# Attention steps with their small products in front, and steps that match the columns of W_base

### What does this kernel compute?

```python
x = x + xattn(layernorm(x), ctx)           # softmax(x ctx^T) ctx, 25088 keys
x = x + attn(layernorm(x), Wq, bq, Wk, bk, Wv, bv)
x = x + ffn(layernorm(x), W_base, b_base, W_gate, A, B)

# attn: q, k, v = projections (DH = 64, 32 heads, 8 key heads repeated 4 times)
scores = einsum('bsdh,bseh->bsde', q, k) / sqrt(DH)
out = einsum('bsde,bseh->bsdh', softmax(scores), v)

# ffn: experts E = 8, rank 16, top 2
result = einsum('bnd,od->bno', x, W_base) + b_base
route_w = top-2 weights of softmax(x W_gate^T), renormalised
h = einsum('bnd,erd->bner', x, A)
result + einsum('bner,eor->bno', h * route_w, B)
```

### What does the change do?

On TensorE a step now does scores, transposes and rows_out first, one behind the other, and then all its chunks. The chunks of a step come from a table: steps of 3, 4 or 2 chunks, so that chunks 16, 32 and 48, which open columns, are each the first chunk of a step. ScalarE and VectorE copy a finished column (keep_base) before the cast and the rest of chunk w instead of after it. ScalarE drains the transposes before the first cast of a step instead of after it, and VectorE's att_norm(0) of step 9 stands ahead of the step's rests.

```diff
--- before.py
+++ after.py
@@ -95,9 +95,9 @@
     BASE_W = FB * DC
     ALL_W = BASE_W + FB * PC
     PRE_W = DC
-    STEP_W = 3
+    W_AT = STEP_CHUNKS
     MORE_W = BASE_W + RING_CH
-    assert OCT * STEP_W == BASE_W - PRE_W
+    assert len(W_AT) == OCT + 1 and W_AT[0] == PRE_W and W_AT[OCT] == BASE_W
 
     def by_pool(w):
         return w < BASE_W and w % 4 == 3
@@ -924,12 +924,18 @@
                     if j == 1:
                         last.then_inc(plain_drained, 1)
 
+            def keep_then_hi(w):
+
+                if (w - RING_CH) % DC == DC - 1:
+                    keep_base((w - RING_CH) // DC)
+                hi_base(w)
+
             def exponent(o):
                 act.wait_ge(att_shifted, o + 1)
                 act.activation(att_e[:, o % 2, :], att_e[:, o % 2, :], ACT.Exp, scale=SCALE).then_inc(att_exped, 1)
 
             for w in range(RING_CH, PRE_W + RING_CH):
-                hi_base(w)
+                keep_then_hi(w)
                 k = w - RING_CH
                 if k in A_AFTER:
                     for g in A_AFTER[k]:
@@ -947,22 +953,12 @@
                     act.wait_ge(v_zeroed, 3)
                     for g in V_AFTER[k]:
                         v_group(g)
-            keep_base(0)
             exponent(0)
 
             def b_group(k):
                 plain_group(H_B + k, b_t[:, 4 * k * P:(4 * k + 4) * P].rearrange("p (a m) -> p a m", a=4))
 
-            def hi_then_keep(w):
-
-                hi_base(w)
-                if (w - RING_CH) % DC == DC - 1:
-                    keep_base((w - RING_CH) // DC)
-
             for o in range(OCT + 1):
-                w = PRE_W + RING_CH + STEP_W * o
-                if o < OCT:
-                    hi_then_keep(w)
                 if o >= 1:
                     if o - 1 >= 4:
                         act.wait_ge(att_out, o - 4)
@@ -970,11 +966,12 @@
                     if o == B_STEP:
                         for k in range(DC // 4):
                             b_group(k)
-                if 1 <= o < OCT:
-                    exponent(o)
                 if o < OCT:
-                    for k in range(1, STEP_W):
-                        hi_then_keep(w + k)
+                    keep_then_hi(W_AT[o] + RING_CH)
+                    if o >= 1:
+                        exponent(o)
+                    for w in range(W_AT[o] + 1, W_AT[o + 1]):
+                        keep_then_hi(w + RING_CH)
             act.activation(warm[:, 0:1], ones[:, 0:1], ACT.Sqrt)
             for w in range(MORE_W, MORE_W + RING_CH):
                 hi_base(w)
@@ -1320,9 +1317,15 @@
                                   att_max[:, o % 2, :].unsqueeze(2).broadcast_to([P, 8, DH]),
                                   ALU.subtract).then_inc(att_shifted, 1)
 
-            for w in range(RING_CH, PRE_W + RING_CH):
+            def keep_then_lo(w):
+
+                if (w - RING_CH) % DC == DC - 1:
+                    keep_base((w - RING_CH) // DC)
                 if not by_pool(w):
                     lo_base(w)
+
+            for w in range(RING_CH, PRE_W + RING_CH):
+                keep_then_lo(w)
                 k = w - RING_CH
                 if k in A_AFTER:
                     for g in A_AFTER[k]:
@@ -1359,14 +1361,10 @@
             for o in range(OCT):
                 if o >= 2:
                     shifted(o)
-                w = PRE_W + RING_CH + STEP_W * o
-                for k in range(STEP_W):
-                    if not by_pool(w + k):
-                        lo_base(w + k)
-                    if (w - RING_CH + k) % DC == DC - 1:
-                        keep_base((w - RING_CH + k) // DC)
                 if o == 9:
                     att_norm(0)
+                for w in range(W_AT[o], W_AT[o + 1]):
+                    keep_then_lo(w + RING_CH)
                 if o in SUM_AT:
                     if o == SUM_AT[0]:
                         dve.wait_ge(plain_done, H_B + DC // 4)
@@ -1736,12 +1734,9 @@
                         last.then_inc(router_done, 1)
 
             for o in range(OCT + 2):
-                w = PRE_W + STEP_W * o
                 if 2 <= o < OCT:
                     pe.wait_ge(att_shifted, o - 1)
                     pair_scores(o)
-                if o < OCT:
-                    base_chunk(w)
                 if 1 <= o <= OCT:
                     pe.wait_ge(att_exped, o)
                     plain_group(h_att(o - 1), [att_e[:, (o - 1) % 2, a * P:(a + 1) * P] for a in range(4)])
@@ -1749,12 +1744,11 @@
                         pe.wait_ge(b_loaded, 16 * EXPERTS)
                         for k in range(DC // 4):
                             plain_group(H_B + k, [b_nat[:, 4 * k + a, :] for a in range(4)])
-                if o < OCT:
-                    base_chunk(w + 1)
                 if o >= 2:
                     rows_out(o - 2)
                 if o < OCT:
-                    base_chunk(w + 2)
+                    for w in range(W_AT[o], W_AT[o + 1]):
+                        base_chunk(w)
                 if o == OCT:
                     router_chunks(0, 4)
             router_chunks(4, 8)
@@ -1819,6 +1813,7 @@
 GATE_AFTER = 5
 SUM_AFTER = 6
 GSUM_AFTER = 7
+STEP_CHUNKS = (16, 19, 22, 25, 28, 32, 35, 38, 41, 44, 48, 51, 54, 57, 60, 62, 64)
 V_AFTER = {9: (0, 1), 11: (2, 3)}
 TURN_AFTER = {(0, 8): 0, (0, 12): 1, (0, 16): 2, (1, 4): 3, (1, 14): 4}
 BIAS_AFTER = {22 + 4 * i: i for i in range(8)}
```

### What does the profiler show before the change?

How to read it: one execution, slowest core, us unless ns; L and a number is a source line. 1 busy time by engine, 2 the same in 40 slices (tenths; PEclk the granted TensorE clock), 3 DMA queues, 4 the chain that set the end, 5 groups by cost and what they waited for, 6 DMA issues and landing times. The chain is left out here.

```text
span 2478.9 us, 36112 instructions
## 1 busy us (share of the span) xinstructions
PE 2444.7 (99%) x11446; PEld 2013.8 (81%) x11446; DVE 1966.2 (79%) x2706; ACT 1098.5 (44%) x1577; POOL 1412.2 (57%) x1052
## 2 busy tenths in 40 slices
PE   6999999999999999999999999999999999999999
PEld 5888888888888888888888888888888888877777
DVE  8888788787888888888888888888888888874456
ACT  4444444444444444444444444444444444433543
POOL 2766666666665655655566565556556555651541
PEclk9999999999999999999999999999999999999999
DMA  9988878888789888889888988888888898789642
GB/s 231 257 221 213 233 203 230 218 208 230 205 231 230 213 204 219 217 220 217 209 220 206 226 217 203 219 223 210 215 217 220 214 216 215 201 187 189 173 119 90
DMA packets 434167, 519.80 MB, mean 210 GB/s; under 512 B 66886, under 2 KB 308550, under 8 KB 431688
## 3 DMA queue, kind: packets, MB, share of 16 engines
q1 hardware_dynamic: 424136, 477.23, 79.0%
q0 software_dynamic: 9984, 41.95, 5.2%
HBM read 488.71 MB, written 30.41 MB: 209 GB/s over the span
## 5 line engine op out<-in xcount | busy, mean ns | idle before, releaser
L621 POOL TENSOR_TENSOR nat_lo<-raw,nat_hi 128x512 fp32r<-128x512 f32 x784 | 1171.0, 1524 | 862.7 <-ACT nat_hi L781 829.7
L1085 DVE TENSOR_TENSOR ch_lo<-tr,ch_hi 128x512 fp32r<-128x512 f32 x784 | 762.6, 973 | 295.5 <-ACT ch_hi L770 291.7
L770 ACT CAST ch_hi<-tr 128x512 fp32r<-128x512 f32 x784 | 481.3, 621 | 797.7 <-PE ps L1493 777.3
L1491 PE MATMUL ps<-ch_hi,xt_hi 128*128 128x512 f32 x1696 | 671.7, 396 | 9.3 <-DVE ch_lo L1085 5.1
L1493 PE MATMUL ps<-ch_hi,xt_lo 128*128 128x512 f32 x1696 | 662.1, 390 | 0.0
L1492 PE MATMUL ps<-ch_lo,xt_hi 128*128 128x512 f32 x1696 | 661.5, 390 | 0.0
L1491 PE MATMUL ps<-nat_hi,pt_hi 128*128 128x512 f32 x1568 | 610.4, 389 | 0.0
L1493 PE MATMUL ps<-nat_hi,pt_lo 128*128 128x512 f32 x1568 | 610.3, 389 | 0.0
L1492 PE MATMUL ps<-nat_lo,pt_hi 128*128 128x512 f32 x1568 | 610.0, 389 | 0.0
L1081 DVE STREAM_TRANSPOSE tr<-quart 128x512 f32<-128x512 f32 x784 | 547.5, 699 | 2.4 <-DMA quart<-in_ctx_dram 2.2
L781 ACT CAST nat_hi<-raw 128x2048 fp32r<-128x2048 f32 x196 | 374.4, 1910 | 207.5 <-PE ps L1493 186.2
(11 more groups left out here) (202 smaller groups left out, 1387.0 us busy)
## 6 DMA issues: line engine op xcount, KB each, us to landing
quart<-in_ctx_dram SPq DMA_DIRECT2D x392, 512.0 KB, 8.4
raw<-in_ctx_dram SPq DMA_DIRECT2D x196, 1024.0 KB, 8.2
wq_in<-in_L_attn_Wq_dram POOLq DMA_DIRECT2D x16, 1024.0 KB, 6.3
win<-in_L_ffn_W_base_dram SPq DMA_DIRECT2D x64, 256.0 KB, 6.8
tr<-wt_dram POOLq DMA_DIRECT2D x64, 256.0 KB, 3.6
wt_dram<-stage SPq DMA_DIRECT2D x32, 256.0 KB, 5.6
wt_dram<-stage_b SPq DMA_DIRECT2D x32, 256.0 KB, 10.3
wq_dram<-wq_out POOLq DMA_DIRECT2D x16, 256.0 KB, 2.3
```

The source lines that it names most:

```text
L621: last = pool.tensor_tensor(nat_lo[:, j, t], raw[:, j % 2, t], nat_hi[:, j, t].bitcast(F32), ALU.subtract)
L770: act.copy(ch_hi[:, c % RING_CH, :], tr[:, c % RING_TR, :]).then_inc(chunk_hi, 1)
L1085: dve.tensor_tensor(ch_lo[:, c % RING_CH, :], tr[:, c % RING_TR, :], ch_hi[:, c % RING_CH, :].bitcast(F32), ALU.subtract).then_inc(chunk_s ...
L1491: pe.matmul(out_, a_hi, b_hi, start=start, stop=False)
```

### How fast was the old version?

| what | before |
|---|---|
| time, median of 3 | 2474.45 us (2474.32 to 2477.35) |
| the profiled execution, its own time | 2480.7 us |
| its span | 2478.9 us |
| TensorE busy | 2444.7 us (99%) |
| VectorE busy | 1966.2 us (79%) |
| ScalarE busy | 1098.5 us (44%) |
| GpSimd busy | 1412.2 us (57%) |
| mean DMA rate | 210 GB/s |

### What did the forecast say?

The prediction took TensorE to set the pace through the attention steps. Its terms, 4.0 + 1.1 - 0.4 = 4.7 us, taken from 2474.45 us gave 2469.8 us, range 2467.0 to 2473.5.

### Did it help?

About level: a run takes 0.24% less time than it did.

| what | before | after |
|---|---|---|
| time, median of 10 | 2474.08 us (2469.80 to 2479.13) | 2468.31 us (2465.36 to 2470.38) |
| ratio of the times | | 0.9976, 95% interval 0.9966 to 0.9986 |
| the profiled execution, its own time | 2480.7 us | 2470.24 us |
| its span | 2478.9 us | 2468.4 us |
| TensorE busy | 2444.7 us | 2439.6 us (99%) |

The change makes the kernel 5.8 us faster in these medians, and the interval goes from 3.5 to 8.4 us. The two profiled executions lie 10.5 us apart, more than the medians, so before anything is explained the spans are cut at events that both have: the start of the first scores, the first product of the router, the first transpose of oc_nat, the end.

A forecast was written before the change was run, and what follows sets the result against it.

The forecast's parts named there:

- waits at the column starts: TensorE's waits for the copy to base_x at the end of each output column: 3.8 us on ScalarE, 0.2 us on VectorE.
- grouping: In the attention steps, one return from transposes to large products saved per step: 0.07 us in some fifteen steps, about 1.1 us.
- 0.4 us lost: In the last two steps, of two chunks, transposes of the last exponents may come 0.1 to 0.5 us early; 0.4 subtracted.
- the chunk after next: At column ends, the copy to base_x was said to stand behind this chunk's cast; single waits 1.05 and 1.36 us.
- All 4.0 us as won: At the column ends, the whole 4.0 us of TensorE's waits for the copy to base_x was counted as gain.
- everything behind the steps follows TensorE: Behind the attention steps, all work was said to follow TensorE, so the full 4.7 us lies on the path.
- one more fall to half speed: Low load from grouped small products: 10 us at half clock costs some 5 us; slower by over 0.2% given 0.08.

### Why was the prediction right, and where it was off?

The forecast was 2469.8 us against 2474.45 us, as the sum of 4.0 us of waits at the column starts, 1.1 us from grouping and 0.4 us lost; measured were 2468.31 against 2474.08 us, a ratio of 0.9976 (0.9966 to 0.9986), so 5.8 us. The traces account for 4.5 us of these. The main cause is that TensorE no longer waits for the copy of a finished column. The rest lies within the interval of the medians (3.5 to 8.4 us), and part of it is likely the clock.

**The main cause, the waits at the column starts, held.** In the kernel before TensorE waited 1.05, 1.00 and 1.36 us for the copy of a finished column at chunks 16, 32 and 48, and 0.34 us in front of the router's products. Its rows at chunk 32 and at the router's two banks:

```profile
2353.57 0.47 PE L1491 MATMUL ps<-ch_hi,xt_hi 128*128 128x512 f32 x1 [1.00 <-ACT base_x L896]
...
2423.89 0.33 PE L1491 MATMUL ps<-ag_hi,xt_hi 128*128 128x136 f32 x1 [0.34 <-ACT base_x L896]
...
2424.70 0.33 PE L1491 MATMUL ps<-ag_hi,xt_hi 128*128 128x136 f32 x1 [0.25 <-DVE base_x L1291]
```

After the change 0.12 us of this are left. By idle time that is 3.6 of the 4.90 us by which the attention steps became shorter (104.83 to 99.93 us; 104.97 to 99.95 us in a second pair of profiles). Idle time understates it: from scores to scores the steps with the waits at chunks 32 and 48 took 7.33 and 7.48 us where 6.10 us is usual, so 1.2 and 1.4 us, and read that way all four waits come to about 4.0 us. With the early copy alone the steps took 102.43 us; with the small products grouped and the columns at the starts of steps, but the late copy, 101.03 us. Where the waits were left in place and only the small products grouped, the steps took 104.59 us and the time did not move (ratio 1.0004). The forecast named the cast in front of the copy as that of the chunk after next. It is that of the fourth chunk after the column's last, which reuses its place in the ring and so had to wait (1.49 us) until TensorE was done with the column; that is what made the copy late.

**The grouping was sized well, but it pays only beside the rest.** Forecast were 0.07 us in each of some fifteen steps. A step of three chunks fell from 6.10 us in the trace of before, by its scores,

```profile
2343.86 0.59 PE L1668 MATMUL ps<-k_t,q_t 48*64 48x64 bf16 x16
...
2349.96 0.59 PE L1668 MATMUL ps<-k_t,q_t 48*64 48x64 bf16 x16
```

to 6.02 us, 0.08 us in each of fourteen steps. Done alone it made the waits at chunks 32 and 48 longer, from 1.00 and 1.36 us to 1.44 us each, and netted 0.24 us.

**"All 4.0 us as won" and "everything behind the steps follows TensorE" were too simple.** Of the 4.0 us, 0.34 and 0.25 us are waits for the last column's two banks at the router's products, and there a new wait took over. The router's stretch, from its first product to the transposes of oc_nat, took 11.48 us before, in a profile without a fall of the clock, and 11.87 us after. TensorE now waits at the transposes of o_norm, in front of which it had no idle time before. The chain of waits of the kernel after (start us, us, what) shows who holds it:

```profile
2418.71 3.58 DMA tr<-wp_dram
2422.31 0.63 ACT more_hi L888
2422.96 0.69 DVE more_lo L1279
2424.13 0.61 DVE o_norm L1358 x2
2424.79 1.09 PE ps L1757 x8
```

VectorE normalises only after it has made the last rest of the summed weights, which waits for a cast and that for a load of 3.58 us. This wait, 0.66 us in TensorE's timeline, gives back 0.4 us net. From the last product of 512 columns to the first transpose of o_norm it took 8.35 us before (the second profile) and 8.43 us after, so at the router nothing was won at all: one wait was exchanged for another. With the early copy alone, in the old order of the steps, it took 8.02 us. The term of the forecast's losses that was named instead, transposes that wait for the last exponents in the steps of two chunks (0.1 to 0.5 us), measured at most 0.08 us: from the last large product to these transposes it is 0.31 us from start to start, where 0.23 us is usual. That the loss came out at the forecast's 0.4 us is luck: it is another wait in another place.

Steps and router's stretch together give 4.90 - 0.39 = 4.5 us. The medians of all executions that came with their clock, 68 of before and 21 of after, differ by as much (2473.20 and 2468.73 us), but they mix chips: on the one chip where both are known to have run the medians differ by 3.0 us (2472.51 and 2469.51 us, 21 and 11 executions). Medians bear out the direction and the rough size, not the last microsecond.

**The clock worked the other way than feared.** The forecast's way to the slow side was one more fall to half speed, since grouping makes stretches of low load. None of the eight profiles shows a fall inside the steps: in the kernel after the granted clock was 1.00 from 2325 to 2425 us, also where the transposes of B joined the other small products. What moved is the router's stretch. In one profile of before its products were granted 0.51 for 10 us (us, busy and instructions of TensorE, its weight loads, VectorE, ScalarE, GpSimd, granted clock, DMA share, GB/s):

```profile
2416.00:2424.00 8.00, 7.66 (x77) 5.81 (x77) 4.08 (x7) 4.24 (x8) 2.52 (x5) 1.00 0.44 130
2424.00:2426.00 2.00, 1.75 (x15) 1.61 (x15) 0.64 (x1) 1.97 (x4) 0.54 (x1) 1.00 0.40 137
2426.00:2436.00 10.00, 10.00 (x61) 9.83 (x59) 3.76 (x8) 2.61 (x7) 2.15 (x4) 0.51 0.39 123
```

The stretch took 16.25 us there and 11.48 us in a second profile of the same kernel without the fall, so one fall costs 4.8 us. Ahead of it TensorE had waited 0.34 and 0.25 us for the last column's two banks, and its products had only 136 columns. The four profiles of kernels with the late copy (before twice, the late copy put back alone, the grouping alone) have this fall twice, the four with the early copy, which don't wait there, never. Over single executions a mean clock of 0.996 or less occurred in 18 of 90 with the late copy (13 of 68 of before, 2 of 11 with the small products grouped and the columns at the starts of steps but the late copy, 3 of 11 with the grouping alone) and in none of 43 with the early copy (21 of after, 11 with the early copy alone, 11 with the early copy and equal steps). The low executions take the means of before and after 5.4 us apart (2474.06 and 2468.69 us), where the medians differ by 4.5 us.

That the order of the copy keeps the clock up is not shown. By chip the counts are 16 of 69 against none of 11 on the first and 2 of 21 against none of 22 on the second (the chip of ten executions of after is not on record), and either alone could be chance. The mean clock also counts falls anywhere in the span. The first profile of before (0.996) had, besides the long fall, three short ones ahead of the steps (0.91 over 20 us each); the profile of the grouping alone had the long fall at a mean clock of 0.998, and none of the 18 has a trace. That the two waits ahead of the router bring the fall about is open too. Two profiles had both waits and no fall (before the second time, and the late copy put back alone). The kernels with the early copy sit idle for 0.37 to 0.73 us at the transposes of o_norm in the same stretch and had none either. The Trainium skill, in "TensorE: Matmul & The Clock Gate", section "A second HAM failure mode: psum-queue depth-cycling", describes a kernel whose TensorE idles briefly between groups of products, by which its clock swings between its two levels. The rows here leave open whether that is at work: two short idles stood ahead of both long falls, and the same two stood in two profiles without one.

### What carries over to other kernels?

Where one engine sets the pace, look for the copies that hand a PSUM bank back to it, and put them ahead of whatever that engine needs only some chunks later; small independent products belong between the last product of a bank and its next first one. Two measures that cover the same wait don't add up (here, on top of the grouping, 3.4 and 3.6 us alone, 4.7 us together), and grouping that takes the small products away from that place costs about what it saves. Before counting a wait as won, look at what the same engine waits for next: the 0.6 us at the router only moved to the next wait. When two profiles differ by more than the medians, cut the spans at common events and compare the granted clock in each part before explaining anything.

### What did the runs show of the hardware?

The granted clock of TensorE fell to half in a stretch where it was busy for 11.75 of 12 us (2424 to 2436 us of before, clock 0.59 on average), with products of 136 columns, and was back at 1.00 near 2436 us; another execution of the same program had no fall there. The same trace has 0.50 from 2242 to 2244 us, in a stretch (2236 to 2258 us) in which TensorE was busy throughout. A busy TensorE is thus no guarantee of full clock.

The entry into a group of small products is not the same for all. Four transposes of 128 columns start 0.23 us after the start of the last large product, as a further large one would; the scores on 48 rows start after 0.32 us, and the products of 18 columns too. The first large product behind a small group takes 0.31 us (transposes) to 0.34 us from start to start instead of 0.23 us. Placing groups side by side saved 0.08 us per step of three groups, no more: four transposes that took 0.36 us from start to start between large products took 0.58 us between the other small groups.

In eight profiles the first scores began between 2313.86 and 2319.06 us of the span, with the same program ahead of them. This scatter of 5.2 us is as large as the effect that was studied, so a single pair of whole spans could not have shown it. Much of it goes with short falls of the clock: windows of 20 us at a granted clock of 0.91 came up three or four times ahead of the first scores in the four profiles that began them latest (2317.60 us and later), and at most twice in the other four.
